# Block 1 of x loaded and modulated ahead of the first expert weights, with fillers from a constant zero

## What was changed

Block 1 of x is issued ahead of the first weight piece. GpSimd forms block 1's product ahead of the first weights' low part, and the low part of the third weight piece ahead of block 3's product. TensorE runs block 1's modulation ahead of all of chunk 0 instead of inside its first half. The fillers read a constant zero that the program's preamble writes, instead of a tile that GpSimd zeroes, and wait for nothing; there are 11 at the begin instead of 10, two of the same form (256 columns, fp32r) behind the matmul for d instead of one fp32 matmul of 64 columns, and two more behind the router's small matmuls.

```diff
@@ -50,8 +50,9 @@
 EPS = 1e-8
 XSCALE = float(C) ** -0.5
 FAR = -3.0e38
-WARM_BEFORE = 10
-WARM_BETWEEN = 1
+WARM_BEFORE = 11
+WARM_BETWEEN = 2
+WARM_BEHIND = 2
 
 GATES_AFTER = 12
 LOGITS_AFTER = {3: (0, 1), 4: (2,), 5: (3,)}
@@ -145,7 +146,7 @@
         hidden = sb("hidden", [C, RING, BLK])
         hid_hi = sb("hid_hi", [C, RING, BLK], F32R)
         hid_lo = sb("hid_lo", [C, RING, BLK], F32R)
-        zeros = hid_lo[:, RING - 1, 0:HALF]
+        zeros = nc.const_aps.tensor(0.0, [128, HALF], F32).bitcast(F32R)
         result = xy
 
 
@@ -180,7 +181,6 @@
         in_up_r, in_down_s, in_down_r = sem("in_up_r"), sem("in_down_s"), sem("in_down_r")
         up_hi_s, up_lo_s, down_hi_s, down_lo_s = sem("up_hi_s"), sem("up_lo_s"), sem("down_hi_s"), sem("down_lo_s")
         routed_hi, routed_lo = sem("routed_hi"), sem("routed_lo")
-        zeros_ready = sem("zeros_ready")
         router_zero, router_hi_done, router_split = sem("router_zero"), sem("router_hi_done"), sem("router_split")
         ys_ready, squares_ready, demod_mm, eps_ready = sem("ys_ready"), sem("squares_ready"), sem("demod_mm"), sem("eps_ready")
         demod_root_done, demod_ready = sem("demod_root_done"), sem("demod_ready")
@@ -237,9 +237,9 @@
             sp.dma_start(cond_router[:], cond_rows_in).then_inc(in_cond, 16)
             for h in range(2):
                 sp.dma_start(x[:, half(h)], in_dram(x_halves, h)).then_inc(in_x0[h], 16)
-            sp.dma_start(up_w[:, 0:2 * C], in_dram(w_up_pairs, 0)).then_inc(in_up_s[0], 16)
             sp.dma_start(x[:, tok(1)].rearrange("p (h c) -> p h c", h=2),
                          x_halves[2 * C:4 * C, :].rearrange("(h p) c -> p h c", h=2)).then_inc(in_x[1], 16)
+            sp.dma_start(up_w[:, 0:2 * C], in_dram(w_up_pairs, 0)).then_inc(in_up_s[0], 16)
             sp.dma_start(up_w[:, 2 * C:4 * C], in_dram(w_up_pairs, 1)).then_inc(in_up_s[1], 16)
             sp.dma_start(up_w[:, 4 * C:SH], w_up_shared).then_inc(in_up_s[2], 16)
             sp.dma_start(small[:], small_rows).then_inc(in_small, 16)
@@ -513,7 +513,6 @@
             def sub(out, full, upper):
                 return nc.gpsimd.tensor_tensor(out, full, upper, ALU.subtract)
 
-            nc.gpsimd.memset(zeros.bitcast(F32), 0.0).then_inc(zeros_ready, 1)
             nc.gpsimd.memset(eps[:], EPS).then_inc(eps_ready, 1)
             nc.gpsimd.memset(router_cond[:], 0.0).then_inc(router_zero, 1)
             nc.gpsimd.memset(router_hi[:].bitcast(F32), 0.0)
@@ -531,18 +530,18 @@
             pool.wait_ge(in_cond, 16)
             pool.wait_ge(router_zero, 1)
             nc.gpsimd.tensor_copy(router_cond[:, PAD:PAD + E], cond_router_w).then_inc(router_cond_done, 1)
+            pool.wait_ge(ys_ready, 1)
+            pool.wait_ge(xy_dve, 2)
+            modulate(1)
             pool.wait_ge(up_hi_s, 1)
-            pool.wait_ge(xy_dve, 2)
             up_low(0)
-            pool.wait_ge(ys_ready, 1)
-            modulate(1)
             pool.wait_ge(up_hi_s, 2)
             pool.wait_ge(x1_lo_dve, 2)
             up_low(1)
             modulate(2)
-            modulate(3)
             pool.wait_ge(up_hi_s, 3)
             up_low(2)
+            modulate(3)
             up_low(3)
             pool.wait_ge(in_small, 16)
             pool.wait_ge(router_zero, 2)
@@ -595,14 +594,11 @@
                 for _ in range(times):
                     nc.tensor.matmul(acc_ps[:, 1, 0:HALF], zeros[:, 0:128], zeros, start=True, stop=True)
 
-            pe.wait_ge(zeros_ready, 1)
             keep_busy(WARM_BEFORE)
 
             pe.wait_ge(squares_ready, 2)
             nc.tensor.matmul(demod_ps, mod_sq[:], ys_sq[:], start=True, stop=True).then_inc(demod_mm, 1)
-            for _ in range(WARM_BETWEEN):
-                nc.tensor.matmul(acc_ps[:, 1, 0:BATCH], zeros[:, 0:C].bitcast(F32), zeros[:, 0:BATCH].bitcast(F32),
-                                 start=True, stop=True)
+            keep_busy(WARM_BETWEEN)
             for h in range(2):
                 pe.wait_ge(xy_dve, h + 1)
                 nc.tensor.matmul(mod_half_ps[h], mod_w[:], xy[:, half(h)], start=True, stop=True).then_inc(mod_mm, 1)
@@ -612,6 +608,7 @@
                 last = nc.tensor.matmul(cond_rows_ps, router_cond[:, bass.ds(PAD - E * b, 2 * NB * E)],
                                         cond[:, bass.ds(b * BPB, BPB)], start=b == 0, stop=b == NB - 1)
             last.then_inc(cond_rows_mm, 1)
+            keep_busy(WARM_BEHIND)
 
             def shared_up(n):
                 b, j = divmod(n, CH)
@@ -626,6 +623,8 @@
                     pe.wait_ge(demod_root_done, 1)
                 w1, w3 = bass.ds(2 * j * C, C), bass.ds((2 * j + 1) * C, C)
                 if n == 0:
+                    pe.wait_ge(xy_pool, 1)
+                    modulated(1)
                     pe.wait_ge(up_hi_s, 1)
                     for h in range(2):
                         outs = [up_ps[:, k, half(h)] for k in range(2)]
@@ -635,9 +634,6 @@
                         pe.wait_ge(up_lo_s, 1)
                         for out, weights in zip(outs, (w1, w3)):
                             nc.tensor.matmul(out, up_lo[:, weights], x1_hi[:, half(h)], start=False, stop=False)
-                        if h == 0:
-                            pe.wait_ge(xy_pool, 1)
-                            modulated(1)
                         pe.wait_ge(x1_lo_dve, h + 1)
                         for out, weights, ready in zip(outs, (w1, w3), (pre_ready, mul_ready)):
                             last = nc.tensor.matmul(out, up_hi[:, weights], x1_lo[:, half(h)], start=False, stop=True)
```

## The computation

```python
# x: (64 batches, 32 tokens, 128), cond: (64, 128)
ys  = cond * 128 ** -0.5
d   = rsqrt(einsum('bi,io->bo', ys * ys, W * W) + 1e-8)
x1  = x + einsum('bsi,io->bso', x * ys[:, None, :], W) * d[:, None, :]     # modulation
# shared experts: 4 chunks of 128 hidden units
shared = sum over chunks of (silu(x1 @ w1.T) * (x1 @ w3.T)) @ w2.T
# 8 routed experts, each weighted by a token's gate (top 2 of 8)
routed = sum over experts of (gelu(x1 @ r1.T) @ r2.T) * gate
out = x1 + (shared / 2 + routed) / 4
```

## Where the time went without the edit

| what | value |
|---|---|
| median of 3 runs | 94.98 us (94.93 to 96.72) |
| profiled execution: its own time, its span | 94.61 us, 92.7 us |
| busy share: PE, PEld, DVE, ACT, POOL | 95%, 78%, 78%, 73%, 47% |
| the chain that ended last | PE 94%, DVE 1%, issue 1% |
| granted TensorE clock over the span | 1.0 |
| issue to landing: the two halves of x's block 0, the first two weight pieces | 2.4 us, 3.0 us (medians) |

### Profiler output for the unedited kernel

The page is one execution under the profiler, slowest core; times in us unless marked ns, Lnnn a source line. Parts: engine busy times, 40 slices in busy tenths (PEclk is TensorE's granted clock), DMA queues, the critical chain, the costliest instruction groups (busy, mean ns, idle before and its releaser), DMA issues.

```text
span 92.7 us, 1327 instructions
## 1 busy us (share of the span) xinstructions
PE 88.4 (95%) x414; PEld 72.1 (78%) x414; DVE 72.5 (78%) x129; ACT 67.3 (73%) x119; POOL 43.8 (47%) x48
## 2 busy tenths in 40 slices
PE   5979999999999999999999999999999999999980
PEld 5957668886888877888888888888888888888970
DVE  0678899999559999962899969799786987799740
ACT  4257979874996849559888778778778778779500
POOL 4166999832019999755050550504514334325500
PEclk9999999999999999999999999999999999999999
DMA  1899920000000000169977655555555567600203
GB/s 42 225 279 311 354 111 0 0 7 0 0 0 0 4 0 0 32 243 272 334 263 198 213 202 182 201 190 175 203 194 174 201 186 209 220 0 0 113 3 110
DMA packets 7525, 12.64 MB, mean 136 GB/s; under 512 B 960, under 2 KB 2240, under 8 KB 7520
## 3 DMA queue, kind: packets, MB, share of 16 engines
q1 hardware_dynamic: 7232, 12.37, 41.1%
q10 hardware_dynamic: 288, 0.20, 0.7%
HBM read 11.45 MB, written 1.11 MB: 136 GB/s over the span
## 4 chain that ended last, share of the span: by engine, by line
PE 94%; DVE 1%; issue 1%; ACT 0%; POOL 0%; DVEq 0%; POOLq 0%
PE up_ps L584 13%; PE up_ps L588 13%; PE up_ps L585 12%; PE acc_ps L588 10%; PE acc_ps L585 10%; PE acc_ps L584 10%; PE misc_ps L588 3%; PE misc_ps L584 3%; PE misc_ps L585 3%; PE acc_ps L596 3%; PE acc_ps L770 2%; PE acc_ps L767 2%; PE acc_ps L766 2%; PE misc_ps L591 2%; PE acc_ps L591 1%; PE misc_ps L684 1%
## 5 line engine op out<-in xcount | busy, mean ns | idle before, releaser
L514 POOL TENSOR_TENSOR hid_lo<-hidden,hid_hi 128x512 fp32r<-128x512 f32 x20 | 25.9, 1296 | 38.8 <-ACT hid_hi L272 38.8
L584 PE MATMUL up_ps<-x_hi,up_hi 128*128 128x512 f32 x50 | 20.7, 414 | 0.0
L588 PE MATMUL up_ps<-x_hi,up_lo 128*128 128x512 f32 x50 | 19.8, 396 | 0.0
L585 PE MATMUL up_ps<-x_lo,up_hi 128*128 128x512 f32 x50 | 19.6, 392 | 0.0
L272 ACT ACTIVATE hid_hi<-hidden 128x512 fp32r<-128x512 f32 x28 | 17.5, 625 | 2.6 <-DVE hidden L352 2.5
L588 PE MATMUL acc_ps<-hid_hi,down_lo 128*128 128x512 f32 x40 | 15.8, 394 | 0.0
L585 PE MATMUL acc_ps<-hid_lo,down_hi 128*128 128x512 f32 x40 | 15.7, 392 | 0.0
L339 ACT ACTIVATE up_ps<-up_ps 128x512 f32<-128x512 f32 x20 | 11.6, 582 | 5.5 <-PE up_ps L588 5.5
L584 PE MATMUL acc_ps<-hid_hi,down_hi 128*128 128x512 f32 x40 | 15.6, 390 | 0.0
L352 DVE TENSOR_TENSOR hidden<-activated,up_ps 128x512 f32<-128x512 f32 x16 | 10.9, 681 | 2.5 <-ACT activated L301 1.3
L301 ACT ACTIVATE activated<-up_ps 128x512 f32<-128x512 f32 x16 | 9.5, 592 | 4.5 <-PE up_ps L588 3.7
(11 more groups left out here) (113 smaller groups left out, 147.4 us busy)
## 6 DMA issues: line engine op xcount, KB each, us to landing
gate_wide<-gate_dram SPq DMA_DIRECT2D x32, 256.0 KB, 3.2
out_blocks<-xy SPq DMA_DIRECT2D x3, 256.0 KB, 3.3
x<-x_blocks SPq DMA_DIRECT2D x2, 256.0 KB, 4.4
up_w<-w_up_routed SPq DMA_DIRECT2D x1, 512.0 KB, 6.4
down_w<-w_down_routed SPq DMA_DIRECT2D x1, 512.0 KB, 7.2
x<-x_halves SPq DMA_DIRECT2D x2, 128.0 KB, 2.4
up_w<-w_up_pairs SPq DMA_DIRECT2D x2, 128.0 KB, 3.0
x<-x_halves SPq DMA_DIRECT2D x1, 256.0 KB, 3.3
```

What stands on the lines that cost most here:

```text
L514: return nc.gpsimd.tensor_tensor(out, full, upper, ALU.subtract)
L584: nc.tensor.matmul(out, w_hi, v_hi, start=first, stop=False)
L585: nc.tensor.matmul(out, w_hi, v_lo, start=False, stop=False)
L588: return nc.tensor.matmul(out, w_lo, v_hi, start=False, stop=last)
```

## On the chip

About level: a run takes 0.47% more time than it did.

The changed kernel took 95.53 us (median of 20 runs, 95.04 to 98.02) against 95.12 us for the kernel before in the same series (20 runs): ratio 1.0047, with a 95% interval of 1.0025 to 1.0068. It is 0.5% slower, outside the forecast range of 94.2 to 95.2.

A forecast was written before the change was run, and what follows sets the result against it. The prediction took TensorE to bound the kernel, so only the start of its dense stream could move the end. Chunk 0 ending 0.3 us earlier gave 94.98 - 0.3 = 94.65 us, range 94.2 to 95.2.

The forecast's parts named there:

- only the moment at which its dense stream begins can move the end: TensorE, whole kernel: 94% of the chain that ended last, gapless after chunk 0, so only its dense stream's start matters.
- 94.98 - 0.3: Whole time: the kernel before's 94.98 us less at most 0.3 us from chunk 0 ending earlier, giving 94.65 us.
- The forecast of the head: TensorE's opening: block 1's modulation starts at about 6.55 us, chunk 0 ends near 8.9 instead of 9.20, 0.3 us earlier.
- raise the rate of the two half-width modulations earlier: TensorE's opening: fillers from about 0.7 instead of 1.10 us raise this rate earlier, but later weights swallow the gain.
- everything behind shifts by 0.3 us: All work after chunk 0: it moves earlier by 0.3 us at most, taking the time to 94.65 us.
- The stated way to lose: Opening: x's block 1 still lands at 5.9 us, modulation starts at 7.0, chunk 0 ends at 9.35; time 95.15 us.

## Review

### Why the prediction was wrong

**The step that failed is "only the moment at which its dense stream begins can move the end".** It was taken from TensorE's 94% of the chain that ended last. It missed two things: time that isn't in the span at all (0.56 us), and a second engine that was almost as late as TensorE (VectorE's logits were complete at 22.60 us, when TensorE could take them at about 22.63). The sum "94.98 - 0.3" therefore put at nothing what the change does outside the span.

**The main cause of the slowdown lies outside the span.** The time from an execution's first to its last instruction did not grow: its median is 93.0 us in the changed kernel and 93.0 to 93.1 in the one before. What grew is the rest of the measured time, from 1.9 to 2.46 us, and that 0.56 us is more than the whole loss of 0.4 to 0.5 us. The changed kernel, and every variant of it with 61 or 62 GpSimd instructions instead of 63, fetches one more 8 KB packet of instructions, about 3 us behind its last transfer. It kept the 0.56 us with the loads in the old order, with GpSimd's old order of two pieces, with the fillers' zeros taken from a tile again, with a wait ahead of the fillers, and with a TensorE program of 460 instead of 467 instructions; and the kernel before did not get it with 467. With two memsets of an unused column added on GpSimd, 63 instructions again, the 0.56 us were gone in all nine runs and the packet in the trace. So two instructions more on GpSimd take the loss away; that it is the number of its instructions that decides rests on this one kernel, and on 61 and 62 having the loss where 63 have not. The two memsets didn't make the kernel faster: its span was 94.1 instead of 93.0 us, for a reason that stays open, and it took 95.97 us. That the 0.56 us can be had back without such a price isn't shown. That the end of the execution waits for this fetch is inferred from the two going together in the eleven traces; which engine fetches, and why a shorter program needs one packet more, stays open.

**The forecast of the head came true in the changed kernel's trace, and not in each execution.** Block 1 was to be modulated at 6.55 us and the second chunk to start at 8.9, 0.3 us earlier; in the trace they were at 6.57 and 8.91. In six traces with the changed loads and with fillers that began at 0.77 or 0.88 us, the second chunk began at 8.62 to 9.38 us, 9.03 on average, against 9.20 and 9.13 in the two traces with the old opening: a gain of 0.1 to 0.2 us rather than 0.3. Two things move it. One is the landing of block 1, whose product began at 5.00 us in the earliest of the six and at 5.76 in another. The other is the moment at which TensorE goes from its lower level (256 filler columns every 0.23 us) to the higher one (512 columns every 0.23 us). The stretches of the profile give a granted clock of 1.00 throughout, but the first half of block 0's modulation took 0.53 us from start to start in two of the traces (second chunk at 8.62 and 8.91) and 1.0 us in three (9.12, 9.24, 9.38). This moment differs by 0.9 us or more between traces: with the same fillers from the same 0.77 us, two were on the higher level at 4.3 us and two still on the lower one at 5.2. The kernel before, with fillers from 1.10 us, took 0.80 us for that half, between the two. So the forecast's "raise the rate of the two half-width modulations earlier" came true in some of the traces with the earlier fillers and not in others.

**Within the span, what the head gained was given back at the router's logits.** The forecast had "everything behind shifts by 0.3 us". TensorE's last matmul ahead of the turn of the logits came 0.29 us earlier than before, but then it waited, and the turn began 0.25 us later (22.91 against 22.66). The same wait of 0.4 to 0.5 us stands in the traces of five of the seven variants of the changed kernel. VectorE makes the logits behind its low parts, the second of which ended 0.55 to 0.56 us behind GpSimd's operation in both traces, and GpSimd's chain was 0.24 us later: x's block 2 landed later, so that its product began 0.34 us later (9.03 against 8.69), and the changed order of two of its pieces made GpSimd stand 0.11 us for ScalarE, while a wait of 0.21 us for block 3 fell away. With that order undone the median was 0.2 us lower, which isn't clear of the noise. Moving the logits one place up in VectorE's order removed TensorE's wait, and the span fell from 93.0 to 92.6 us. So the wait is shown as a loss within the span. How much of the 0.4 us belongs to the change is less sure: the same move in the kernel before brought 0.2 us in the two runs that can be compared. Why block 2 landed later isn't settled.

**The stated way to lose** was block 1 landing at 5.9 us, with 95.15 us. It landed at 5.3. That the 95.15 lies nearer to the measured 95.53 than the forecast does is luck, as its reason had no part in the result. It was also too cheap: with the two loads in their old order block 1 landed at 6.3 us and the kernel took 96.46 us. The range was wrong because it held only changes of the span.

### What to carry to other kernels

Put the executions' own times beside their spans before explaining a difference of half a per cent: here the span was level and the rest had grown by 0.56 us, which no view of the span would have told. A remedy has to be measured as a whole: two idle instructions took the 0.56 us back, and the kernel was slower all the same. A chain that shows one engine with 94% may hide a second that is almost as late; at each point where the engines meet, look how long before its use the other engine's result is ready (here less than 0.1 us), not only for listed waits. A gain of 0.3 us ahead of such a point is worth nothing until the other engine's chain is shortened too.

### What the runs showed of the hardware

- In the traces of the seven kernels with 61 or 62 GpSimd instructions one 8 KB packet of the instruction queue begins about 3 us behind the last store's packets (in the changed kernel at 95.16 us, the last store's at 92.22), and the own time of these kernels was 2.28 to 2.58 us above the span. In the four kernels with 63 there is no such packet, and the difference was 1.83 to 1.94 us.
- VectorE's subtraction of two SBUF tensors (512 columns) took 0.68 us alone. Where it began while an operation of GpSimd on SBUF was running, five times in each of the eleven traces, it took 0.80 to 1.79 us and ended 0.54 to 0.55 us behind GpSimd's operation. GpSimd's third low part of x1, which began while one of VectorE's was running, took 1.74 to 1.77 us in these traces, and the ones before it 1.28 to 1.32.
- Fillers of 128 columns were poor ones here: with 8 of them among 14, TensorE stayed on the lower level until about 10 us, against about 5 with 10 fillers of 256 columns (the halves of block 0's modulation took 0.96 us and 0.99 us from start to start, against 0.80 and 0.53), and the kernel took 97.74 us.
- The constant, a tile of one column (128x1 in the trace) that the fillers read as 256 columns, served as weights and as moving data at the pace of a real tile: 0.23 us for 256 columns, as in the kernel whose fillers read a zeroed tile.
- The matmul stream of the kernel with two idle memsets ran 1.4% slower than the changed kernel's (0.233 against 0.230 us a matmul from 40 us on, in the traces), with a granted clock that still read 1.00 by stretches and 0.996 to 1.0 over its nine executions. Its cause is open.
